# Six input loads in place of four, more filler products, and another order of the opening, in a two-layer recurrence

### What is the reference?

```python
def layer0(x, h, Wx, Wh, b):          # 512 steps
    h = tanh(x[t] @ Wx + b + h @ Wh)
def layer1(h, z, W, b, alpha):        # 512 steps
    gate = sigmoid(h @ W[:, :256].T + z[t] @ W[:, 256:].T + b)
    h = tanh(h * (1 - alpha) + gate * z[t])
x = x + layer0(x, cond_1024, ...)
x = x + layer1(cond_1024, x, ...)
```

### What does the change do?

The four loads become six, in the order in which the opening needs the data, with wx, wh, w1z and w1h each cut by output half: the first (266 KB) has the vectors, x of 5 and 6, and the half of wx for output half 0; the second (197 KB) x of 7 and the other half of wx; the third (328 KB) x of 0 and wh; the fourth (262 KB) x of 1 to 4; the fifth and sixth (262 KB each) w1z and w1h. TensorE multiplies zeros eleven times and not eight. Output half 0 of the products of x 6 and x 5 is done behind the first load, half 1 behind the second. x of 1 and 2 is one product of 128 columns, at the place where x of 1 alone was; x of 3 and 4 is another, between `multiply_z(0)` and `recur0(2)`, where x of 2, 3 and 4 stood between `recur0(0)` and `multiply_z(-1)`. VectorE's `add_bias0` follow these, that of 3 and 4 behind round 0 of layer 1. ScalarE's copy of the condition and `seed0(0)` wait for its own tanh of step -2, where they waited for TensorE's step -1. The host packs the inputs to match, which is left out below.

```diff
@@ -35,10 +35,15 @@
-X_PARTS = (5, 6, 7), (0, 1), (2, 3, 4)
-
-
-def two_recurrences(nc, first, second, third, w1h, out):
+LOADS = (("vectors", "x5", "x6", "wx0"), ("x7", "wx1"), ("x0", "wh0", "wh1"), ("x1", "x2", "x3", "x4"), ("w1z0", "w1z1"), ("w1h0", "w1h1"))
+
+
+def width(piece):
+
+    return VECTORS if piece == "vectors" else NC * CHUNKS if piece[0] == "x" else NC * P
+
+
+def two_recurrences(nc, loads, out):
     fp32 = mybir.dt.float32
     ALU = mybir.AluOpType
     ACT = mybir.ActivationFunctionType
@@ -53,18 +58,21 @@
         def sem(name):
             return ctx.enter_context(nc.semaphore(name))
-        parts = [sb(name, _SHAPES[name]) for name in ("first", "second", "third")]
-        x_cols, weights = {}, []
-        for i, steps in enumerate(X_PARTS):
-            end = VECTORS * (i == 0)
-            for k in steps:
-                begin, end = end, end + NC * CHUNKS
-                x_cols[k] = parts[i][:, begin:end].rearrange("p (c r) -> p c r", c=NC)
-            weights.append(parts[i][:, end:end + NC * D].rearrange("p (c d) -> p c d", c=NC))
-        wx_sb, wh_sb, w1z_sb = weights
-        w1h_sb = sb("w1h_sb", [P, NC, D])
-        later_x = parts[2][:, 0:len(X_PARTS[2]) * NC * CHUNKS].rearrange("p (k c r) -> p k c r", c=NC, r=CHUNKS)
-        bias0_cols, bias1_cols, alpha_cols, cond_cols = (parts[0][:, i * NC:(i + 1) * NC] for i in range(4))
+        pieces, parts = {}, []
+        for i, names in enumerate(LOADS):
+            parts.append(sb(f"part_{i}", [P, sum(width(name) for name in names)]))
+            end = 0
+            for name in names:
+                begin, end = end, end + width(name)
+                pieces[name] = parts[i][:, begin:end]
+
+        def halves_of(piece):
+            return pieces[piece].rearrange("p (c r) -> p c r", c=NC)
+
+        x_cols = [halves_of(f"x{k}") for k in range(STEPS)]
+        x12, x34 = (parts[3][:, i * NC * CHUNKS:(i + 2) * NC * CHUNKS].rearrange("p (k c r) -> p k c r", k=2, c=NC) for i in (0, 2))
+        wx_sb, wh_sb, w1z_sb, w1h_sb = ([halves_of(f"{name}{o}") for o in range(NC)] for name in ("wx", "wh", "w1z", "w1h"))
+        bias0_cols, bias1_cols, alpha_cols, cond_cols = (pieces["vectors"][:, i * NC:(i + 1) * NC] for i in range(4))
         idle = sb("idle", [P, FILL], mybir.dt.bfloat16)
         begun_signal = sb("begun_signal", [P, 1])
         ones = sb("ones", [P, 1])
@@ -119,7 +127,7 @@
         def sum0(t):
             return acc0[t % 2][:, 0:NC * CHUNKS]
-        x_banks = {6: acc0[0], 7: acc0[1], 0: acc1[1][:, 0, :], 1: acc1[0][:, 1, :], 2: acc1[0][:, 0, :]}
+        x_banks = {6: acc0[0], 7: acc0[1], 0: acc1[1][:, 0, :], 1: acc1[0][:, 0, :], 3: acc1[1][:, 0, :]}
         def x_product(k, steps):
@@ -127,8 +135,7 @@
                 return mixed[:, :, 0:CHUNKS].unsqueeze(1)
             return x_banks[k][:, 0:steps * NC * CHUNKS].rearrange("p (k o r) -> p k o r", k=steps, o=NC)
-        first_loaded, second_loaded, third_loaded = sem("first_loaded"), sem("second_loaded"), sem("third_loaded")
-        w1h_loaded = sem("w1h_loaded")
+        loaded = [sem(f"part_{i}_loaded") for i in range(len(LOADS))]
         idle_ready = sem("idle_ready")
         cleared = sem("cleared")
@@ -187,10 +194,8 @@
         @block.sync
         def _(sp):
-            sp.dma_start(parts[0][:, :], first).then_inc(first_loaded, DMA_INC)
-            sp.dma_start(parts[1][:, :], second).then_inc(second_loaded, DMA_INC)
-            sp.dma_start(parts[2][:, :], third).then_inc(third_loaded, DMA_INC)
-            sp.dma_start(w1h_sb[:, :, :], w1h).then_inc(w1h_loaded, DMA_INC)
+            for i in range(len(LOADS)):
+                sp.dma_start(parts[i][:, :], loads[i]).then_inc(loaded[i], DMA_INC)
             for begin, end in zip((0,) + STORE_ENDS, STORE_ENDS):
                 sp.wait_ge(out_added, end)
                 sp.dma_start(out[:, begin:end], out_cols[:, begin:end]).then_inc(stored, DMA_INC)
@@ -210,22 +215,27 @@
         def _(pe):
             def product(out, rows, w, c, o, start=False):
                 for j in range(P // TILE):
-                    last = nc.tensor.matmul(out[TILE * j:TILE * (j + 1)], w[:, c, o * P + TILE * j:o * P + TILE * (j + 1)], rows,
+                    last = nc.tensor.matmul(out[TILE * j:TILE * (j + 1)], w[o][:, c, TILE * j:TILE * (j + 1)], rows,
                                             start=start, stop=False, skip_group_check=True)
                 return last
             def whole_product(out, rows, w, c, o):
-                return nc.tensor.matmul(out, w[:, c, o * P:(o + 1) * P], rows, start=False, stop=False, skip_group_check=True)
-
-            def multiply_x(k, halves=False):
+                return nc.tensor.matmul(out, w[o][:, c, :], rows, start=False, stop=False, skip_group_check=True)
+
+            def multiply_x_half(k, o, start):
+                for c in range(NC):
+                    last = product(x_product(k, 1)[:, 0, o, :], x_cols[k][:, c, :], wx_sb, c, o, start=c == 0 and start)
+                return last
+
+            def multiply_x(k):
+                multiply_x_half(k, 0, True)
+                multiply_x_half(k, 1, False).then_inc(x_multiplied, 1)
+
+            def multiply_x_pair(k, pair):
                 for o in range(NC):
                     for c in range(NC):
-                        if k == 2:
-                            last = product(x_product(k, 3)[:, :, o, :], later_x[:, :, c, :], wx_sb, c, o, start=o == c == 0)
-                        else:
-                            last = product(x_product(k, 1)[:, 0, o, :], x_cols[k][:, c, :], wx_sb, c, o, start=c == 0 and (o == 0 or halves))
-                    if halves or o == NC - 1:
-                        last.then_inc(x_multiplied, 1)
+                        last = product(x_product(k, 2)[:, :, o, :], pair[:, :, c, :], wx_sb, c, o, start=o == c == 0)
+                last.then_inc(x_multiplied, 1)
             def recur0(t, halves=None, multiply=product):
                 for c in range(NC):
@@ -284,31 +294,40 @@
                     fill(acc1[u][:, o, :])
             for o in range(NC):
                 fill(mixed[:, o, :])
-            pe.wait_ge(first_loaded, DMA_INC)
-            multiply_x(6)
-            multiply_x(5, halves=True)
+            for o in range(NC):
+                fill(acc1[1][:, o, :])
+            fill(acc1[0][:, 0, :])
+            pe.wait_ge(loaded[0], DMA_INC)
+            multiply_x_half(6, 0, True)
+            multiply_x_half(5, 0, True).then_inc(x_multiplied, 1)
+            pe.wait_ge(loaded[1], DMA_INC)
+            multiply_x_half(6, 1, False).then_inc(x_multiplied, 1)
+            multiply_x_half(5, 1, True).then_inc(x_multiplied, 1)
             multiply_x(7)
-            pe.wait_ge(second_loaded, DMA_INC)
+            pe.wait_ge(loaded[2], DMA_INC)
             pe.wait_ge(xw_ready, 1)
             recur0(-2, 0)
             multiply_x(0)
             pe.wait_ge(xw_ready, 3)
             recur0(-1, NC)
-            multiply_x(1)
+            pe.wait_ge(loaded[3], DMA_INC)
+            multiply_x_pair(1, x12)
             pe.wait_ge(h0_fed, 1)
             recur0(0)
-            pe.wait_ge(third_loaded, DMA_INC)
-            multiply_x(2)
+            pe.wait_ge(loaded[4], DMA_INC)
             for t in range(1, BEGUN + 1):
                 pe.wait_ge(z_ready, t)
-                if t == 2:
+                if t == 3:
                     pe.wait_ge(xw_ready, 6)
                 multiply_z(t - 2, alone=True)
+                if t == 2:
+                    pe.wait_ge(gate_ready, gates(-1))
+                    multiply_x_pair(3, x34)
                 pe.wait_ge(h0_fed, t + 1)
                 recur0(t)
             pe.wait_ge(z_ready, FULL + 2)
             multiply_z(FULL)
-            pe.wait_ge(w1h_loaded, DMA_INC)
+            pe.wait_ge(loaded[5], DMA_INC)
             for u in range(FULL, STEPS1):
                 full_step(u, u + LAG + 1, u + 3, NC * (u - FULL))
             count_agreed()
@@ -337,11 +356,9 @@
                 return nc.scalar.activation(state0(t), sum0(t).rearrange("p (c r) -> p c r", c=NC), ACT.Tanh)
             def step0_halves(t, sums):
-                if t % STEPS == STEPS - 1:
-                    nc.scalar.activation(h0[t % 2][:, :, 0], cond_cols, ACT.Copy)
                 for c in range(NC):
                     if t == -AHEAD:
-                        act.wait_ge(x_multiplied, 2 + c)
+                        act.wait_ge(x_multiplied, 1 + 2 * c)
                     else:
                         act.wait_ge(summed0, NC * (t + AHEAD))
                     tanh = nc.scalar.activation(state0(t)[:, c, :], sums[c], ACT.Tanh, bias=bias0_cols[:, c:c + 1])
@@ -379,10 +396,11 @@
             act.wait_ge(cleared, 1)
             nc.scalar.activation(begun_signal[:, :], ones[:, :], ACT.Sigmoid)
-            act.wait_ge(first_loaded, DMA_INC)
+            act.wait_ge(loaded[0], DMA_INC)
```

(33 more changed lines are left out.)

### Where does the old version spend its time?

The page is one execution under the profiler, slowest core; times in us unless marked ns, Lnnn a source line. Parts: engine busy times, 40 slices in busy tenths (PEclk is TensorE's granted clock), DMA queues, the critical chain, the costliest instruction groups (busy, mean ns, idle before and its releaser), DMA issues.

```text
span 86.1 us, 4873 instructions; the slowest of 8 cores (83.2 to 86.1 us)
## 1 busy us (share of the span) xinstructions
PE 75.3 (88%) x2060; PEld 67.9 (79%) x2060; DVE 62.7 (73%) x332; ACT 63.8 (74%) x338; POOL 0.3 (0%) x5
## 2 busy tenths in 40 slices
PE   4739979999996999999799999699999969999951
PEld 2239979987896988997699989699899868998940
DVE  1012236998999887789887878978778987878891
ACT  6002264999996989988699899788999858788940
POOL 1000000000000000000000000000000000000000
PEclk9999999999999999999999999999999999999998
DMA  0996000000000000000000000000000000021012
GB/s 5 228 293 183 24 8 0 8 4 8 4 8 0 0 8 0 8 0 8 0 11 4 8 0 8 0 0 8 0 8 0 8 0 8 4 72 61 8 63 59
DMA packets 1318, 2.41 MB, mean 28 GB/s; under 512 B 144, under 2 KB 784, under 8 KB 1296
## 3 DMA queue, kind: packets, MB, share of 16 engines
q1 hardware_dynamic: 1296, 2.10, 8.5%
HBM read 1.58 MB, written 0.52 MB: 24 GB/s over the span
## 4 chain that ended last, share of the span: by engine, by line
ACT 38%; DVE 32%; PE 18%; DMA 6%; issue 3%
PE acc L213 16%; DVE gated L482 14%; ACT h L431 10%; DVE mixed L487 7%; ACT gate L358 7%; DMA first<-first_dram 6%; ACT acc L331 5%; ACT h L337 5%; ACT squares L366 5%; ACT gate L356 3%; DVE slopes L504 2%; DVE z L478 2%; DVE moves L533 1%; DVE partly L519 1%; DVE sloped L524 1%
## 5 line engine op out<-in xcount | busy, mean ns | idle before, releaser
L213 PE MATMUL acc<-h,second 128*64 128x64 f32 x704 | 29.5, 227 | 0.6 <-ACT h L347 0.4
L213 PE MATMUL acc<-h,w1h_sb 128*64 128x64 f32 x576 | 24.7, 228 | 4.3 <-DVE h L536 2.6
L213 PEld LDWEIGHTS acc<-h,w1h_sb 128*64 128x64 f32 x576 | 19.7, 137 | 9.2 <-ACT h L431 5.2
L213 PE MATMUL acc<-z,third 128*64 128x64 f32 x672 | 26.8, 222 | 0.0
L213 PEld LDWEIGHTS acc<-h,second 128*64 128x64 f32 x704 | 24.8, 140 | 1.1 <-ACT h L347 0.6
L213 PEld LDWEIGHTS acc<-z,third 128*64 128x64 f32 x672 | 23.4, 138 | 0.0
L482 DVE TENSOR_TENSOR gated<-gate,z 128x64 f32<-128x64 f32 x80 | 14.7, 221 | 7.4 <-ACT gate L358 7.0
L358 ACT ACTIVATE gate<-acc 128x64 f32<-128x64 f32 x72 | 12.2, 222 | 3.7 <-PE acc L213 3.6
L431 ACT ACTIVATE h<-mixed 128x64 f32<-128x64 f32 x62 | 11.1, 223 | 3.9
L487 DVE TENSOR_TENSOR mixed<-leaked,gated 128x64 f32<-128x64 f32 x72 | 13.0, 225 | 0.0
L331 ACT ACTIVATE acc<-xw 128x128 f32<-128x128 f32 x42 | 12.1, 288 | 1.0 <-PE acc L213 1.0
(11 more groups left out here) (59 smaller groups left out, 47.0 us busy)
## 6 DMA issues: line engine op xcount, KB each, us to landing
first<-first_dram SPq DMA_DIRECT2D x1, 452.0 KB, 4.9
third<-third_dram SPq DMA_DIRECT2D x1, 448.0 KB, 7.3
second<-second_dram SPq DMA_DIRECT2D x1, 384.0 KB, 6.0
out_dram<-out_cols SPq DMA_DIRECT2D x3, 128.0 KB, 2.1
w1h_sb<-w1h_dram SPq DMA_DIRECT2D x1, 256.0 KB, 7.6
out_dram<-out_cols SPq DMA_DIRECT2D x2, 64.0 KB, 1.6
```

The lines of the kernel that those rows point to most:

```text
L213: last = nc.tensor.matmul(out[TILE * j:TILE * (j + 1)], w[:, c, o * P + TILE * j:o * P + TILE * (j + 1)], rows, start=start, stop=False, s ...
```

### How fast was the old version?

| what | value |
|---|---|
| time, 3 runs | 87.67 us median (87.31 to 89.15) |
| the profiled execution: its time, its span on the slowest core | 87.85 us, 86.1 us |
| spans of cores 0 to 3 in it | 86.1, 83.2, 83.2, 85.2 us |
| spans of cores 4 to 7 in it | 84.1, 85.7, 83.8, 85.0 us |
| mean granted TensorE clock of the eight cores | 0.995 to 1.000 |
| busy share of core 0's span: PE, DVE, ACT | 88%, 73%, 74% |
| chain that ended last: ACT, DVE, PE, DMA | 38%, 32%, 18%, 6% |
| the DMA's entry in that chain | the first load, 0.74 to 5.65 us |
| landings on core 0, us after the issue: first, second, third, w1h | 4.9, 6.0, 7.3, 7.6 |
| sizes of these loads | 452, 384, 448, 256 KB |

### What happened to the run time?

Run time went down by 0.91%.

The changed kernel takes 86.92 us (median of 17 runs, 86.44 to 87.42); the kernel before took 87.66 us beside it (median of 17, 87.15 to 89.37). The ratio is 0.9909, with a 95% interval of 0.9884 to 0.9934: 0.9% faster, clear of noise and well under 2%.

A forecast was written before the change was run, and what follows sets the result against it. The slowest core's arrival at step 2 of layer 0 was taken to bound the kernel: 7.5 + 6.1 + 0.1 + 71.0 = 84.7 us, 1.4 less than 86.1. From 87.67 that gave 86.2 us, range 85.3 to 87.3.

The forecast's parts named there:

- What bounds it: Opening only: from step 2 of layer 0 both cores compared have 71.0 us left, so the slowest core's arrival counts.
- Half pace on the late core: Core 0's opening: x 6's products take 1.12 us, against 0.69; three more zero products and a smaller first load prevent it.
- What makes the pace slow: TensorE ahead of x 6: a long gap (1.83 us on core 0, 0.69 on core 1) leaves it at half pace.
- The start of step -2: Wait for the third load: 791 KB against 836, so about 7.1 us on core 0, 7.5 on the latest.
- The order: Step -2 to step 2: 1.47 us leave, about 0.4 and 0.9 return; 6.1 us again, plus 0.1 for a seed.
- The sum: Slowest core's span: 7.5 + 6.1 + 0.1 + 71.0 = 84.7 us, 1.4 less than 86.1.
- The other side: Opening: smaller-row loads land later, step -2 beyond 9 us, order costs 0.5 us: 89.5 us; slower by over 2% 0.05.

The follow-up runs named there:

- the second run with four loads: The changed kernel with its six loads merged to four, all else kept, run again in more rounds: 86.22 us, ratio 0.9813 to the kernel before.

### Why was the prediction right, and where it missed?

Forecast were 86.2 us and no difference beyond 2%; measured 86.92 beside 87.66 of the kernel before, a ratio of 0.991. The time lies in the stated range, but the gain was half of the 1.5 us forecast. The main cause of the gain: the slowest core no longer runs the opening with TensorE at half pace. What kept it small: the load with wh, which the first recurrent step (step -2) needs, landed later and not sooner.

- **What bounds it: right.** The prediction said that only the slowest core's arrival at step 2 of layer 0 counts, since about 71 us of the same rounds follow on each core. Before the change the traced spans are that arrival plus 70.96 to 71.09 us, after it plus 71.19 to 71.37. The time is set by whichever of eight cores has the worst opening, and that differs from one execution to the next.
- **Half pace on the late core: right in what it costs and what ends it, and the main cause of what was gained.** The prediction said that after a long idle time ahead of x 6 TensorE runs at half pace, and that more zero products and a smaller first load keep it fast everywhere. Before, a core of 85.8 us or more showed up in 44 of 56 executions; with the change in 1 of 23. On the traced slowest core, 8.31 us to step -2, 6.75 to step 2 and 71.04 behind became 8.24, 5.71 and 71.25: of the net 0.9 us, 0.67 is TensorE's pace behind step -2. Ahead of it pace had cost this core about 1.1 us more (x 6, 5 and 7 in 2.62 us, where another core took 1.53), and that saving was used up by the wait for the load with wh. The next slowest kind of core sets the limit then: one that stood at that load until 7.90 us had a span of 85.0 before the change already. Neither part of the change does it alone. With the three zero products alone 14 of 24 executions still had such a core, and the traced one had its first load at 5.77 us and ran 1.07 us a group of 16 where 0.64 is full pace (1.2 GHz against 2.4). With the loads and the order but eight zero products, 9 of 12 had one: in the traced one TensorE had reached full pace, stood 2.32 us at the load with wh, and had the granted clock at 0.50 until 11 us.
- **What makes the pace slow: inexact.** The prediction had the gap slow TensorE down, and TensorE fast everywhere once the gap was gone. But it begins slow: the zero products come 0.32 us apart, and end at 4.8 us on most cores and earlier, down to 4.4, on those where the pace has already risen; with zero products alone one core went on at half pace in x 6 (1.12 us) with no gap ahead and reached full pace by 6.4 us, and with 0.95 us of gap another did so only at about 9.5. The gap puts off the rise. In the change, too, five of eight cores begin x 6 at half pace, and all have left it by step -2. How much of this needs the smaller first load stays open: with the new order and eleven zero products but a first load of 452 KB as before, none of 10 executions had a core of 85.8 us or more; with the old order besides, 2 of 6 had one, and neither was traced. The Trainium skill, page "TensorE: Matmul & The Clock Gate", section "What's actually happening", has the clock at half when idle and at full after sustained activity, by a monitor that runs freely and doesn't restart with the kernel. The traces agree: with the same work from 1.1 us on, the changed kernel's core 4 took 0.45 us for its first half group at 4.47 us, at full pace, while core 1 took 0.70 at 4.75 and was still partly slow in x 7 at 6.51.
- **The start of step -2: the step that missed.** The prediction had 7.5 us on the latest core, where 7.90 was read before for a core that waits for the load, by counting the bytes up to the end of the load with wh, as 791 KB for 836. These two are in different units; like for like it is 772 for 836, so the count would have promised more. Measured: 8.24 us, and 8.02 in a second trace. Fewer bytes did not make it land sooner. The first two loads land by about 4.6 us, sooner than the 5.0 and 5.7 forecast, and the third then takes to 8 us on the worst cores. Two terms were left out. The loads issued behind it hold it up: with loads four to six held back it took at most 5.0 us from issue to landing for 6.6, and every core started step -2 by 7.3 us. And it is now the third to be issued, at 1.65 us, and not the second, at 1.17: with the same order and zero products in four loads, where it is the second, it took about as long from its issue (at most 6.3 us) and the latest starts were 7.30 and 7.48 us. So the six loads give back 0.5 to 0.9 us at step -2 on the slowest core; that the place in the queue is the reason is likely, and no run moved it alone. In time, four loads gave 0.990 and 0.981 of the kernel before, six loads 0.991 and 0.989; but the 0.981 is flattered, as the kernel before had four cores at a granted clock of 0.97 in that session and this one had none, and on one chip the six loads took 86.71 us and four loads with the old order 86.52. The later start is shown, a difference in time is likely and not resolved. The Trainium skill, page "DMA: Bandwidth & Descriptors", section "Why a DMA increments its semaphore by 16 and not by 1", has a load complete only when each of up to 16 engines has finished its share, at its own time. That would fit a third load that is late while later ones move; no run here shows the single engines' shares.
- **The order: its sign missed, small.** The prediction counted 6.1 us from step -2 to step 2 in both kernels and 0.1 more behind. The new order takes 5.71 us for 6.08, 0.22 of it ahead of step 0, where a wait of 0.43 us for ScalarE is gone. Behind step 2 it takes 71.25 us for 71.04, where ScalarE waits 0.85 us for VectorE's late addition. Net about 0.15 us is gained per core. The kernel with the old order and everything else of the change measured a ratio of 0.9905, beside 0.9909 for the change in another session, which doesn't resolve 0.15 us; no execution of 12 had a core over 85.7 us, so the order isn't what carries the gain.
- **The sum.** 84.7 us was forecast for the slowest core, 85.2 came: 0.74 later at step -2 (8.24 for 7.5), 0.39 less from there to step 2 (5.71 for 6.1), and 0.15 more behind (71.25 for 71.0 and the 0.1 allowed for the late seed).
- **The other side.** The way to lose was said to be six loads that land later, so that step -2 starts beyond 9 us, and an order that costs 0.5 us. The load with wh did land later, but the latest traced start was 8.24 us, and the order gained.

### What carries over to other kernels?

When the metric is the slowest of eight cores, read the opening on all of them and count how many executions have a late core: one trace of the zero-product kernel looked cured and half of its executions were not. A wait for a load costs twice where TensorE then restarts at half pace, so look at what stands on either side of each wait, both at the first load and at the ones behind. Cutting loads finer brings the first one forward and can push back the one that the chain waits for; look at that one's place in the queue and at its landing, and not only at the bytes ahead of it.

### What did the runs show of the hardware?

- A wait of 1.97 or 2.32 us at a load after work at full pace was followed by half pace (1.07 us a group of 16 for 0.64), at once after the longer one and about 1.2 us after work had resumed behind the other; eight waits of 1.40 to 1.79 us after full pace, behind x 7, weren't followed by it up to step 2, in the traces at hand.
- The profile prints the granted clock as 1.00 in the opening of every core, although products there take 1.07 to 1.12 us and not 0.64; it shows 0.50 only after the clock had once risen and fell again. In an opening the pace has to be read from the durations.
- With the later loads behind it the 320 KB load took 6.1 us from issue to landing on core 2, with them held back 4.7, but the three loads then issued behind it took 3.7 us each in the median.
- In the first two sessions of experiments cores 4 to 7 had a mean granted clock of about 0.97 in 35 of 39 executions of the kernel before, in all 12 with zero products alone and in 10 of 12 of the change with the old order, but in none of 12 of the change with eight zero products and none of 6 of the second run with four loads. In the traced run with zero products alone the way from step 2 to the end took 71.43 to 71.49 us there, and 71.04 to 71.15 on cores 0 to 3. What sets this off stays open; a ratio between kernels on different sides of it isn't one of the kernels alone.
